# Score banks for each batch of a unit, three shared PSUM banks and interleaved VectorE chains in a cross-attention and mixture-of-experts kernel

## The edit

The second pair of score banks (psT) takes the place of ps3 and ps4, so that batch 1 of a unit no longer uses the banks of batch 0. In the loop the projections, transposes, logits, ranks and outputs share ps0 to ps2, with new waits for the bank's last reader; ps3 and ps4 are now views of psT, used after the loop. The orders of TensorE and ScalarE within a step are rewritten: both scores stand at the head of TensorE's step, both exponentials of ScalarE follow each other, and the transposes and evacuations of the inputs are split in x and context. On VectorE a chain can place other instructions between the issue of a link and the wait for it: the weighing of the eight slots stands in the chain of the root of the norms, the statistics of the inputs in the router's scores, the residual additions and the statistics of x1 in the chains of groups and assignment. GpSimd's scatter of a unit is cut in two parts, the second one step later. The diff, cut to its core:

```diff
...
 
-        ps = [pb(f"ps{n}", [P, 512]) for n in range(5)]
         psS = pb("psS", [P, 2, 2, 2 * P])
+        psT = pb("psT", [P, 2, 2, 2 * P])
+        ps = [pb(f"ps{n}", [P, 512]) for n in range(3)] + [psT[:, n].rearrange("p a n -> p (a n)") for n in range(2)]
+        score_banks = [psS, psT]
         psO = pb("psO", [P, 512])
...
             def project_q(u, j):
 
-                b = 2 * u.n + j
                 pe.wait_ge(e_x, u.n + 1)
+                if j == 0:
+                    ge(pe, y_done, 2 * u.n - 2)
+                else:
+                    pe.wait_ge(pb_free, 2 * u.n + 1)
                 tok = slice(j * P, (j + 1) * P)
-                if j == 0:
-                    ge(pe, y_done, 2 * u.n - 3)
-                ge(pe, pa_free, b)
                 for k in range(2):
-                    m = pe.matmul(ps[2 - 2 * j][:, :], lnT[:, k, tok], w_lat[:, k, 0:2 * D], start=k == 0, stop=k == 1)
+                    m = pe.matmul(ps[1 - j][:, :], lnT[:, k, tok], w_lat[:, k, 0:2 * D], start=k == 0, stop=k == 1)
                 m.then_inc(pa_full, 1)
...
+            def turn_k(u, j):
+                pe.wait_ge(scaled[j], u.n + 1)
+                if j == 0:
+                    pe.wait_ge(e_x, upto(u.n + 2, UNITS))
+                else:
+                    pe.wait_ge(e_k, 2 * u.n + 1)
+                for k in range(2):
+                    pe.transpose(ps[1][:, k * D:k * D + P], raw[:, j, 2 * D + k * P:2 * D + (k + 1) * P], ident[:, :])
+                    m = pe.transpose(ps[1][:, k * D + P:(k + 1) * D], raw[:, j, D + k * P:D + (k + 1) * P], ident[:, :])
                 m.then_inc(t_k, 1)
 
...
-                ge(pe, pt_ev, b)
+                ge(pe, pt_ev, b - 1)
+                bank = score_banks[j]
                 for r in range(2):
-                    pe.matmul(psS[:, r], ones_row[:, :], mask_row[0:1, u.par, j], start=True, stop=False)
+                    pe.matmul(bank[:, r], ones_row[:, :], mask_row[0:1, u.par, j], start=True, stop=False)
                 for ch in range(2):
                     for r in range(2):
                         rows = slice(r * DH, (r + 1) * DH)
-                        m = pe.matmul(psS[:, r, ch], qT[rows, u.par, ch, j, :],
+                        m = pe.matmul(bank[:, r, ch], qT[rows, u.par, ch, j, :],
                                       kT[rows, 2 * u.par + j, ch, :], start=False, stop=ch == 1)
                 m.then_inc(s_full, 1)
...
             def out_proj(u, j):
                 b = 2 * u.n + j
                 pe.wait_ge(ot_ev, b + 1)
-
-                pe.wait_ge(pb_free, upto(2 * u.n + 4, NB))
                 if j == 0:
-                    pe.wait_ge(pa_free, upto(2 * u.n + 3, NB))
-                    ge(pe, e_n, u.n - 1)
+                    pe.wait_ge(pc_free, upto(2 * u.n + 3, NB))
+                    ge(pe, lg_exp, u.n - 1)
                 else:
-                    ge(pe, lg_exp, u.n - 1)
+                    pe.wait_ge(e_k, upto(2 * u.n + 4, NB))
+                    ge(pe, y_done, 2 * u.n)
                 for k in range(2):
-                    m = pe.matmul(ps[2 + j][:, 0:D], oT[:, k * P:(k + 1) * P], w_o[:, k, :], start=k == 0, stop=k == 1)
+                    m = pe.matmul(ps[2 - j][:, 0:D], oT[:, k * P:(k + 1) * P], w_o[:, k, :], start=k == 0, stop=k == 1)
                 m.then_inc(y_full, 1)
 
...
                 scores(s, 0)
                 if r.exists():
                     positions(r)
+                scores(s, 1)
                 if a.exists():
+                    project_kv(a)
                     project_q(a, 0)
-                    project_kv(a)
                     project_q(a, 1)
                 turn_probs(s, 0)
+                if (s + 2).exists():
+                    turn_x(s + 2)
+                if a.exists():
+                    project_v(a, 0)
                 if cc.exists():
                     turn_n1(cc)
-                if a.exists():
-                    project_v(a, 0)
-                scores(s, 1)
                 mix_values(s, 0)
                 if a.exists():
                     project_v(a, 1)
                 if cc.exists():
                     logits(cc)
-                out_proj(s, 0)
+                turn_probs(s, 1)
+                if (s + 2).exists():
+                    turn_c(s + 2)
                 if a.exists():
                     turn_k(a, 0)
-                turn_probs(s, 1)
+                out_proj(s, 0)
+                mix_values(s, 1)
                 if a.exists():
                     turn_k(a, 1)
                     turn_q(a)
-                mix_values(s, 1)
-                if (s + 2).exists():
-                    turn_inputs(s + 2)
                 out_proj(s, 1)
...
                 a, cc = s + 1, s + -2
+                if (s + 2).exists():
+                    normalise_x(s + 2)
                 if cc.exists():
                     rows_to_scatter(cc, 0)
                     rows_to_scatter(cc, 1)
                 if (s + 2).exists():
-                    normalise_x(s + 2)
+                    normalise_c(s + 2)
                 exps(s, 0)
+                exps(s, 1)
+                if a.exists():
+                    projected_kv(a, 0)
+                weigh_probs(s, 0)
                 if a.exists():
                     projected_q(a, 0)
-                weigh_probs(s, 0)
-                if a.exists():
-                    projected_kv(a, 0)
                     projected_kv(a, 1)
+                    projected_q(a, 1)
                 probs_copy(s, 0)
                 if a.exists():
-                    projected_q(a, 1)
+                    values_copy(a, 0)
                 if cc.exists():
                     n1_copy(cc)
+                weigh_probs(s, 1)
+                if a.exists():
+                    values_copy(a, 1)
                 if (s + 2).exists():
-                    normalise_c(s + 2)
-                if a.exists():
-                    values_copy(a, 0)
-                exps(s, 1)
-                o_copy(s, 0)
-                weigh_probs(s, 1)
+                    inputs_x(s + 2)
                 if cc.exists():
                     logit_exp(cc)
+                o_copy(s, 0)
+                probs_copy(s, 1)
                 if a.exists():
                     k_copy(a, 0)
-                probs_copy(s, 1)
+                if (s + 2).exists():
+                    inputs_c(s + 2)
+                o_copy(s, 1)
                 if a.exists():
                     k_copy(a, 1)
                     q_copy(a)
-                    values_copy(a, 1)
                 else:
                     rows_to_scatter(s + -1, 0)
                     rows_to_scatter(s + -1, 1)
-                o_copy(s, 1)
-                if (s + 2).exists():
-                    inputs(s + 2)
...
 
-            def chain(order, per_unit, u):
+            def chain(order, per_unit, u, meanwhile=None):
 
                 n = [0]
 
                 def link(ins):
                     n[0] += 1
                     ins.then_inc(order, 1)
+                    if meanwhile:
+                        meanwhile(n[0])
                     ge(dve, order, per_unit * u.n + n[0])
 
...
+            def x1_statistics(u, j):
+                dve.wait_ge(y_done, 2 * u.n + j + 1)
+                dve.bn_stats(stats[:, 4 + j, :], x1[:, at(2 * u.n + j, 1), :].rearrange("p a n -> p (a n)"))\
+                   .then_inc(dX, 1)
+
+            def gather(run):
                 new, old = parts_of(run)
-                if old:
-                    u = run + -4
-                    ge(dve, y_done, 2 * u.n + 2)
-                    for j in range(2):
-                        m = dve.bn_stats(stats[:, 4 + j, :], x1[:, at(2 * u.n + j, 1), :].rearrange("p a n -> p (a n)"))
-                    link(m)
-                else:
-                    link(dve.bn_stats(stats[:, 4, :], c_in[:, run.par, 0, :]))
                 if new:
                     ge(dve, dI, run.n + 1)
...
+            def weigh_slot(u, q):
+
+                j, k = q // TOPK, q % TOPK
+                m = dve.scalar_tensor_tensor(wj[:, j, k, :], code2[:, j, :], c8[:, j, k:k + 1], wts[:, j, :],
+                                             ALU.is_equal, ALU.mult, accum_out=paid(u)[:, j, k, D:D + 1])
+                if q == 2 * TOPK - 1:
+                    m.then_inc(dR, 1)
...
-                    input_statistics(run)
+                run, ahead, prev = s + 3, s + 4, s + -1
+
+                def between_needs(n):
+                    if n == C_LINKS + 1:
+                        residual(prev, 1)
+                    if n == C_LINKS + 3:
+                        x1_statistics(prev, 1)
+
+                def between_moves(n):
+                    if n == B_LINKS + 1:
+                        gather(run)
+
+                def between_roots(n):
+                    if r.exists() and 2 <= n < 2 + 2 * TOPK:
+                        weigh_slot(r, n - 2)
+
+                def between_scores(n):
```

(183 more changed lines are left out.)

141 lines of the change are left out of this document (74 added, 67 removed).

## The program it belongs to

```python
q = ln @ Wq.T
kv = jnp.concatenate([xn @ Wkv.T, ln @ Wlkv.T], axis=1)
k, v = (kv[..., :INNER], kv[..., INNER:])
qn = rmsnorm(q, qn_g) * SCALE
kn = rmsnorm(k, kn_g)
attn = jnp.einsum('bhid,bhjd->bhij', qn, kn)
attn = jnp.where(full_mask[:, None, None, :], attn, -jnp.finfo(attn.dtype).max)
attn = jax.nn.softmax(attn, axis=-1)
out = jnp.einsum('bhij,bhjd->bhid', attn, v)
x = x + (out.reshape(b, m, INNER) @ Wo.T + bo)
# router on layernorm(x): sigmoid scores, best 2 of 4 groups, best 4 experts, weights
expert_out = jnp.einsum('tei,ehi->teh', silu(gate) * up, down_w)   # the chosen experts only
x = x + mixed + shared
```

## Where the time went without the edit

| | |
|---|---|
| time, median of 3 runs | 1462.27 us (1457.32 to 1462.77) |
| the profiled execution | 1458.82 us, span 1457.0 us, mean granted TensorE clock 0.985 |
| TensorE (PE) busy | 1344.1 us, 92% of the span |
| VectorE (DVE) busy | 1050.4 us, 72% |
| ScalarE (ACT) busy | 1064.3 us, 73% |
| GpSimd (POOL) busy | 622.1 us, 43% |
| chain that ended last | PE 73%, DVE 11%, issue 6%, ACT 6% |

### One profiled run, no edit

One profiled execution on the slowest core, in us unless ns is written; L12 is line 12 of the kernel. 1 busy time (PEld: TensorE's weight loads), 2 busy tenths in 40 slices (PEclk: granted clock), 3 DMA queues, 4 the chain that ended last, 5 costly groups with the idle time before them and its releaser, 6 DMA issues.

```text
span 1457.0 us, 33128 instructions
## 1 busy us (share of the span) xinstructions
PE 1344.1 (92%) x8742; PEld 1043.4 (72%) x8742; DVE 1050.4 (72%) x4504; ACT 1064.3 (73%) x2886; POOL 622.1 (43%) x663
## 2 busy tenths in 40 slices
PE   3899999999999999999996899999999999999997
PEld 1555656565565656555564789999999999988886
DVE  3459898898988889898886745555555555547877
ACT  3699898998989898998986447666676666654332
POOL 1103444444444544444442636666666656640000
PEclk9899999999999999999998899999999999999999
DMA  7223434344443434444433765555555555428775
GB/s 231 84 96 125 160 123 161 127 161 144 148 157 123 161 126 157 133 166 147 150 107 119 254 228 167 172 172 175 172 172 171 172 168 170 141 96 326 276 277 208
DMA packets 142819, 241.27 MB, mean 166 GB/s; under 512 B 21035, under 2 KB 106925, under 8 KB 141360
## 3 DMA queue, kind: packets, MB, share of 16 engines
q1 hardware_dynamic: 116528, 171.74, 36.5%
q0 software_dynamic: 26112, 67.42, 13.2%
HBM read 101.68 MB, written 118.00 MB: 151 GB/s over the span
## 4 chain that ended last, share of the span: by engine, by line
PE 73%; DVE 11%; issue 6%; ACT 6%; DMA 2%; SPq 1%; POOL 1%; ACTq 0%; DVEq 0%
PE ps L878 18%; PE psS L888 9%; PE ps L618 8%; PE ps L810 5%; PE psS L676 5%; PE psS L685 4%; PE ps L869 4%; PE ps L627 4%; ACT arena L1012 3%; PE psS L672 2%; PE ps L630 2%; PE psO L698 2%; PE ps L714 2%; PE ps L642 2%; PE psS L819 2%
## 5 line engine op out<-in xcount | busy, mean ns | idle before, releaser
L568 POOL DMA_INDIRECT expert_out<-pay,dest x288 | 282.0, 979 | 180.6 <-issue 139.3
L547 POOL DMA_INDIRECT lists<-pay,slot x168 | 175.8, 1047 | 218.5 <-DVE slot L1428 96.9
L1550 DVE TENSOR_TENSOR history<-history,ps 128x128 f32<-128x128 f32 x288 | 83.3, 289 | 203.4 <-ACT history L1182 203.4
L1182 ACT ACTIVATE history<-ps 128x128 f32<-128x128 f32 x288 | 79.8, 277 | 138.8 <-PE ps L878 138.8
L888 PE MATMUL psS<-arena,history 128*128 x576 | 172.6, 382 | 0.3 <-DVE history L1550 0.3
L878 PEld LDWEIGHTS ps<-pad 128*128 128x128 f32 x1152 | 151.5, 192 | 9.2 <-ACT pad L1171 1.7
L878 PEld LDWEIGHTS ps<-pad,hist_j 128*128 128x128 f32 x1152 | 152.0, 192 | 7.3
L878 PE MATMUL ps<-pad 128*128 128x128 f32 x1152 | 152.0, 275 | 1.5 <-ACT pad L1176 1.5
L878 PE MATMUL ps<-pad,hist_j 128*128 128x128 f32 x1152 | 152.7, 276 | 0.0
L1557 DVE TENSOR_SCALAR pay<-psS,dest 128x256 f32<-128x256 f32 x288 | 139.4, 484 | 2.0 <-PE psS L888 1.9
L1004 ACT ACTIVATE arena<-psS,nmax 128x256 f32<-128x256 f32 x256 | 117.7, 471 | 29.9 <-DVE nmax L1306 28.7
(11 more groups left out here) (195 smaller groups left out, 3148.4 us busy)
## 6 DMA issues: line engine op xcount, KB each, us to landing
lists<-pad SPq DMA_DIRECT2D x72, 516.0 KB, 5.1
pay<-lists SPq DMA_DIRECT2D x288, 129.0 KB, 2.1
arena<-expert_out SPq DMA_DIRECT2D x32, 1024.0 KB, 5.6
pay<-pay SPq DMA_DIRECT2D x40, 384.0 KB, 3.4
x<-in_x SPq DMA_DIRECT2D x32, 256.0 KB
out<-arena SPq DMA_DIRECT2D x32, 256.0 KB, 4.5
arena<-arena SPq DMA_DIRECT2D x20, 384.0 KB, 3.2
arena<-in_ctx SPq DMA_DIRECT2D x32, 192.0 KB
```

Source lines behind the costliest of these rows:

```text
L547: pool.indirect_dma_start(lists, bass.IndirectOffsetOnAxis(ap=slots(u)[:, j, k:k + 1], axis=0), paid(u)[:, j, k, :], None).then_inc(scat[u ...
L568: pool.indirect_dma_start(expert_out, bass.IndirectOffsetOnAxis(ap=dest[:, t % DESTS, 1:2], axis=0), yy[n], None, bounds_check=T * TOPK - ...
```

## A guess before measuring

The prediction took TensorE to bound the attention loop, with VectorE and ScalarE close behind. Its sum was 1462 - 32 x 0.5 = 1446 us, with a range from 1414 to 1478 us.

## On the chip

Faster: a run takes 2.7% less time than it did.

The changed kernel takes 1421.37 us (median of 4 runs, 1420.41 to 1421.67), the kernel before 1460.12 us beside it (1457.32 to 1462.77). The ratio is 0.9734, 95% interval 0.971 to 0.9757: 38.8 us less. The profiled executions have spans of 1457.0 and 1419.9 us, 37.1 us apart.

What follows compares the result with a forecast made beforehand.

Steps and rivals of the forecast that it cites:

- a step of 23.5 us: Attention loop, 200 to 600 us: a step lasts 23.5 us, TensorE busy 93% and bounding it, VectorE and ScalarE 90% each.
- I estimate a third of it, 0.5 us a step: Attention loop: of TensorE's 1.5 us idle time a step, 0.5 us comes back in each of 32 steps.
- the forecast's ceiling: Attention loop: at most TensorE's idle time comes back, 1.5 us in each of some 32 steps, 48 us in all.
- the four waits: TensorE's listed waits for ScalarE's evacuations and VectorE's scaling of the heads: 25.4 us in 17 steps, 1.5 us a step.
- three shared banks would tie TensorE to ScalarE's order: Attention loop: both exponentials precede every evacuation of the projections, so only a third of the idle time comes back.
- The forecast's strongest reason for a loss: Root's chain: eight weighings add 2 us; second q projection's bank waits; 0.7 us more a step, 1484 us; slower's chance 0.30.
- The expert stage and the tail keep their time: After the attention loop: the expert stage and the tail were claimed to take the same time as before.

## Review

### Why the time fell by 39 us where 16 were forecast

The prediction read the attention loop rightly in the main: a step of 23.5 us (measured 23.2), TensorE idle 1.5 us of it in four waits for ScalarE and VectorE, no work taken away, and that idle time as the most that could come back. The direction was right. The step that failed is the size: "I estimate a third of it, 0.5 us a step". A step got 1.38 us shorter, from 23.23 to 21.85 us, 42.8 us in 31 steps.

- By the windows from 200 to 400 us, TensorE's busy time a step fell from 21.68 to 21.35 us (186.67 and 195.41 of 200 us), and its idle time from 1.55 to 0.50 us. So two thirds of the idle time came back, not one, and 0.33 us of busy time with it, which the forecast's ceiling had left out. Why the busy time shrank was not tried.
- The main cause is that batch 1's softmax left the loop, the chain of waits that sets the length of a step. Before, batch 1's scores shared the banks of batch 0, so its maximum came in the middle of the step, and behind it on VectorE stood the root of the norms, then the reciprocal sums; ScalarE's weighting of the probabilities and TensorE's transposes waited for these. One instruction of 0.55 us on VectorE behind batch 1's maximum added 21 us to the kernel before (most steps took 23.59 us instead of 23.27, the others lost more at a lower clock), and nothing to the changed one (1417.5 us against 1421.4). Ahead of the square sums in the kernel before it added nothing (ratio 1.0000, 0.9983 to 1.0016). So the place counted and not VectorE's total, and the change took this place off the path. What share of the gain belongs to the second pair of banks, to the new orders or to the split scatter is open: no run tried one of them alone.
- The forecast listed the four waits, but did not follow the chain behind them. It took them for waits for evacuations and for the scaling of the heads; one, 3.8 of the 25.4 us, is the wait for the weighting of batch 1's probabilities, and all four stand in the stretch behind batch 1's scores. So they read as one delay shared out over four places, and not as four that come back one by one.
- The filled waits (an independent VectorE instruction between a link and the wait for it) were needed as well, and the forecast gave them no term. With the same order but each link waited for before the fill was issued, the kernel took 1559.7 us. A weighing and a link took 0.40 us instead of 0.27, TensorE waited 2.2 us a step for the choice of the experts and then ran at a mean clock of 0.86 to 0.90. The fills alone in the old order took 1522.9 us; a collision of VectorE with GpSimd, 2.1 us a step, explains that loss. Neither half as run is a gain by itself, but each has a loss of its own in it that the changed kernel does not have.
- The forecast took only a third because three shared banks would tie TensorE to ScalarE's order. That did not cost what was feared. ScalarE is busy 95% in the loop and now stands on the chain, but TensorE waits only 0.50 us a step, and not at all in front of the second q projection, though both exponentials stand ahead of the evacuation that frees its bank.
- The forecast's strongest reason for a loss, eight weighings as 2 us more in the chain of the root, was wrong twice. The size: in the root's gaps a link with a weighing takes 0.27 us and a link alone 0.22, some 0.4 us for eight. With the fills alone, batch 1's maximum to the reciprocal sums took 3.98 us instead of 3.83. The place: this chain is no longer in the loop, for VectorE has 2.0 us a step of idle time in front of the square sums (36.9 us in 36 waits, two a step).
- "The expert stage and the tail keep their time" missed 6.6 us: from the first maximum of the last step to the end it took 695.8 us instead of 689.2. GpSimd's last scatter starts 77.4 us after that maximum (at 801.42 us) instead of 71.0 us (at 838.75 us), and from there to the end it is 618 us in both. That the scatter of a unit now ends one step later is a likely cause, but the old scatter was not tried in the changed kernel, and this stretch varies: with the old scatter and one more instruction ahead of the square sums it took 692.8 us.

Sum by the profiled executions: 0.9 us at the start, 42.8 us in the loop, less 6.6 us at the end, 37.1 us.

### What to carry to other kernels

When three engines are all near 90% busy, the share says little about what sets the step: follow the chain of one step back through each wait, and look for a value that a shared buffer forces to be made late. A small additional instruction at two places of the same engine tells a loop from a load: it lengthens the step in the loop and costs nothing in a place with slack. Read its price from single steps: of 0.55 us, 0.32 us came out in most steps here, and a lower clock in the others doubled the whole. Gains from a new order and from a shorter engine need not add up; here each half as run made the kernel slower, for a loss that the whole change avoids.

### What the runs showed of the hardware

- An independent VectorE instruction in the wait between two dependent ones saved 0.13 us: a pair took 0.27 us from start to start instead of 0.40. In a chain without fills each dependent instruction took 0.22 us.
- VectorE's addition of 64 columns took 1.85 us instead of 0.23 beside GpSimd's addition of 512 columns. Batch 0's maximum, which reads PSUM, stands beside that same GpSimd addition in the changed kernel and keeps its 1.23 us.
- Lost slack can cost more than its length. When TensorE waited once a step, 2.2 us, for VectorE, the mean granted clock of the loop fell from 1.00 to 0.86 to 0.90, and the context projection's first four matmuls behind the wait took 3.51 us instead of 1.98. The idle time of a step alone does not tell: in the kernel before with the fills alone (1522.9 us) TensorE idled 3.2 us a step, in several waits of 1.5 us and less, and the clock stayed at 1.00 from 200 to 600 us.
